# Copies and additions of finished banks put first, and the start reordered, in a two-layer graph kernel

### What is the reference?

```python
# layer 0: Chebyshev hops of order 2, both matrices are adj
h = maximum(layernorm(x), 0)
x1 = einsum('bnf,nw->bwf', h, A)
x2 = 2 * einsum('bnf,nw->bwf', x1, A) - h      # the same two hops again for A2 = A
x = x + relu(stack([h, x1, x2, x1, x2]).reshape(b, n, -1) @ Theta1 + bias)
# layer 1: graph attention
h = maximum(layernorm(x), 0)
g = h @ w
e = leaky_relu((g @ a_src)[:, :, None] + (g @ a_dst)[:, None, :], 0.2)
x = x + softmax(where(adj > 0, e, -inf)) @ g
```

### What does the change do?

In every piece the copies of finished banks on ScalarE and the additions on VectorE go ahead of the calls for projections. In front, before the loop of pieces: the zero mask on GpSimd is 16 columns wide, not 512, and the order of rounding and masks there is another; the norms of tile 1 come between the sums of Theta and their split in high and low parts; ht of tile 1 is copied ahead of z2 of tile 0; several of VectorE's calls change places; and a projection is issued in two halves, with the transposes and the plain half of a tile ahead of the fp32r half of the one before in places.

```diff
@@ gpsimd, front
-            nc.gpsimd.tensor_scalar(mask[:, 0, :], zeros, 0.0, None, ALU.is_gt).then_inc(zeros_ready, 1)
+            nc.gpsimd.tensor_scalar(mask[:, 0, 0:16], zeros[:, 0:16], 0.0, None, ALU.is_gt).then_inc(zeros_ready, 1)
 
             high_h(0)
             pool.wait_ge(zeros_ready, 2)
             first_high(0)
-            make_mask(0)
             first_high(1)
             high_h(1)
+            make_mask(0)
+            first_high(2)
             make_mask(1)
-            first_high(2)
             make_mask(2)
@@ scalar
             copy_ht(0, PS_T)
             normalise(1)
+            copy_ht(1, PS_T)
             deviation(2)
             keep_z2(0)
-            copy_ht(1, PS_T)
...
             for s in range(1, LAST + NT):
+                for n in (0, 7):
+                    for m in range(TILES):
+                        if done_slot(n, m) == s:
+                            copy_product(n, m)
                 for j in range(JOBS):
                     if project_slot(j) == s:
                         copy_ht(j, PS_T)
...
                 if s < LAST - 3:
                     high(s + 3)
-                for n in (0, 7):
-                    for m in range(TILES):
-                        if done_slot(n, m) == s:
-                            copy_product(n, m)
@@ vector
                 nc.vector.tensor_tensor(t_cat[:, 2, :], th[:, 0, :], t_cat[:, 0, :], ALU.subtract).then_inc(set_up, 1)
+
+            def split_thetas():
+
                 dve.wait_ge(set_up, 4)
...
             sum_thetas()
             norms(1)
+            split_thetas()
             low_h(0)
             stats_a(2)
-            low(0)
-            stage_z0(0)
-            norms(2)
             dve.wait_ge(w_done, 1)
             nc.vector.tensor_copy(w_t, ps[:, PS_W, 0:D]).then_inc(set_up, 1)
+            norms(2)
+            stage_z0(0)
             low_h(1)
-            low_part(0, 0)
             dve.wait_ge(w_done, 2)
             nc.vector.tensor_copy(w_ext[:, D:D + 2], ps[:, PS_W, 0:2]).then_inc(set_up, 1)
+            low_part(0, 0)
+            low(0)
             stats_a(3)
-            low(1)
             stage_z0(1)
             norms(3)
+            low(1)
...
             for s in range(1, LAST + NT):
-                for j in range(JOBS):
-                    if project_slot(j) == s - 1:
-                        stage_z0(j)
                 for n in range(PRODUCTS):
                     for m in range(TILES):
                         if n % 7 and done_slot(n, m) == s:
                             add_product(n, m)
+                for j in range(JOBS):
+                    if project_slot(j) == s - 1:
+                        stage_z0(j)
@@ tensor
-            def project_a(j):
+            def project_plain(j):
...
+            def project_r(j):
+
                 pe.wait_ge(ht_lo_ready, j + 1)
...
             transposes(0, PS_T)
-            project_a(0)
+            project_plain(0)
             transposes(1, PS_T)
             pe.wait_ge(w_in, 3 * DMA)
             nc.tensor.transpose(ps[:, PS_W, 0:D], w_ext[:, 0:D], ident[:, :]).then_inc(w_done, 1)
-            project_a(1)
+            project_r(0)
             pe.wait_ge(set_up, 8)
             nc.tensor.matmul(ps[:, PS_W, 0:2], w_t, a_cols, start=True, stop=True).then_inc(w_done, 1)
+            project_plain(1)
+            project_r(1)
             transposes(2, PS_T)
             chunk(0)
-            project_a(2)
+            project_plain(2)
+            project_r(2)
...
-                        project_a(j)
+                        project_plain(j)
+                        project_r(j)
```

### What did one profiled run look like?

One profiled execution on the slowest core, in us unless ns is written; L12 is line 12 of the kernel. 1 busy time (PEld: TensorE's weight loads), 2 busy tenths in 40 slices (PEclk: granted clock), 3 DMA queues, 4 the chain that ended last, 5 costly groups with the idle time before them and its releaser, 6 DMA issues.

```text
span 1237.6 us, 21798 instructions
## 1 busy us (share of the span) xinstructions
PE 1216.6 (98%) x7972; PEld 1101.1 (89%) x7972; DVE 931.7 (75%) x1553; ACT 464.3 (38%) x1028; POOL 410.0 (33%) x412
## 2 busy tenths in 40 slices
PE   7999999999999999999999999999999999999998
PEld 6888888888888888888888889999999999999998
DVE  7756779976756657966788979968777777777774
ACT  6877764323332343663355775340101010101101
POOL 6642247666554587335124344310000000000000
PEclk9999999999999999999999999999999999999999
DMA  7976568989988779949768899314122130404011
GB/s 194 261 212 192 187 227 280 315 284 188 277 291 272 238 208 236 281 154 265 194 211 278 298 317 320 116 61 136 36 102 87 50 111 26 136 0 136 0 35 34
DMA packets 216787, 224.26 MB, mean 181 GB/s; under 512 B 79808, under 2 KB 148320, under 8 KB 215680
## 3 DMA queue, kind: packets, MB, share of 16 engines
q1 hardware_dynamic: 204432, 182.04, 51.3%
q0 software_dynamic: 12272, 41.18, 8.9%
HBM read 147.39 MB, written 67.39 MB: 174 GB/s over the span
## 4 chain that ended last, share of the span: by engine, by line
PE 95%; DVE 1%; issue 1%; POOL 1%; ACT 0%; DMA 0%; DVEq 0%; POOLq 0%; ACTq 0%
PE ps L1393 37%; PE ps L1374 16%; PE ps L1375 16%; PE ps L1376 16%; PE ps L1327 2%; PE ps L1291 2%; PE ps L1302 2%; PE ps L1314 1%; PE ps L1316 1%; PE ps L1315 1%; POOL mask L584 1%; PE ps L1463 1%; DMA z_scratch<-z_st 0%; DVE nmr L1028 0%; DVE blocks L989 0%
## 5 line engine op out<-in xcount | busy, mean ns | idle before, releaser
L1393 PE MATMUL ps<-g,wt 128*128 128x129 f32 (+1 forms) x4032 | 456.8, 276 | 0.0
L1393 PEld LDWEIGHTS ps<-g,wt 128*128 128x128 f32 x4032 | 454.0, 192 | 1.6 <-issue 0.2
L1374 PE MATMUL ps<-parts,a_hi 128*128 128x512 f32 x896 | 355.5, 397 | 6.2 <-ACT blocks L730 4.5
L1376 PE MATMUL ps<-parts,a_lo 128*128 128x512 f32 x896 | 350.4, 391 | 0.0
L1375 PE MATMUL ps<-parts,a_hi 128*128 128x512 f32 x896 | 350.4, 391 | 0.0
L931 DVE TENSOR_TENSOR a_lo<-a_raw,a_hi 128x512 fp32r<-128x512 f32 x224 | 187.0, 836 | 122.7 <-ACT a_hi L724 121.9
L724 ACT ACTIVATE a_hi<-a_raw 128x512 fp32r<-128x512 f32 x221 | 139.4, 631 | 277.8 <-PE ps L1376 273.2
L1374 PEld LDWEIGHTS ps<-parts,a_hi 128*128 128x128 f32 x896 | 169.1, 189 | 40.3 <-issue 6.5
L1376 PEld LDWEIGHTS ps<-parts,a_lo 128*128 128x128 f32 x896 | 168.9, 188 | 35.9
L1375 PEld LDWEIGHTS ps<-parts,a_hi 128*128 128x128 f32 x896 | 169.3, 189 | 32.3
L1103 DVE SCALAR_TENSOR_TENSOR wt<-a_raw,rq,mt 128x2048 f32<-128x2048 f32 x64 | 149.4, 2349 | 44.1 <-PE ps L1393 44.1
(11 more groups left out here) (112 smaller groups left out, 1046.5 us busy)
## 6 DMA issues: line engine op xcount, KB each, us to landing
a_raw<-in_adj SPq DMA_DIRECT2D x160, 256.0 KB, 4.1
xt<-in_x SPq DMA_DIRECT2D x64, 256.0 KB, 3.9
z_scratch<-z_st POOLq DMA_DIRECT2D x64, 256.0 KB, 3.6
zin<-z_scratch SPq DMA_DIRECT2D x64, 256.0 KB, 4.0
sum_scratch<-a_raw SPq DMA_DIRECT2D x64, 256.0 KB, 4.2
a_raw<-sum_scratch SPq DMA_DIRECT2D x64, 256.0 KB, 4.3
xt<-in_adj SPq DMA_DIRECT2D x48, 256.0 KB, 4.5
g<-g_scratch SPq DMA_DIRECT2D x8, 1040.0 KB, 7.9
```

Of the source, the lines that this page charges most:

```text
L1374: nc.tensor.matmul(acc(n, m), a_hi[:, q, mm, :], hi, start=k == 0, stop=False)
L1376: last = nc.tensor.matmul(acc(n, m), a_lo[:, q, mm, :], hi, start=False, stop=k == TILES - 1)
L1393: last = nc.tensor.matmul(ps[:, t // PER, col:col + GC], wt[:, u, P * t:P * (t + 1)], g[e][:, jj * NW + u, 0:GC], start=opens, stop=True, ...
```

### How long did it take before?

| | |
|---|---|
| time, median of 3 runs | 1239.81 us (1238.69 to 1240.23) |
| profiled execution, its own time | 1239.31 us |
| span in its profile | 1237.6 us |
| TensorE busy | 1216.6 us, 98% |
| VectorE busy | 931.7 us, 75% |
| ScalarE busy | 464.3 us, 38% |
| GpSimd busy | 410.0 us, 33% |
| mean granted TensorE clock | 0.997 |

### What was expected?

TensorE, busy 1216.6 of 1237.6 us, was taken to set the end. Copy waits with their clock 7.7, additions 1.2 and front 2.0 sum to 10.9 us; with 0.6 kept back, 1229.5 us (range 1226.0 to 1234.5).

### Did it help?

The kernel now needs 0.89% less time.

The changed kernel takes 1228.7 us (median of 6 runs, 1227.81 to 1229.87), against 1239.85 us before, measured beside it. The ratio is 0.9911, with a 95% interval of 0.9900 to 0.9922: about 11 us, or 0.9%, faster. The profiled execution took 1228.0 us, its span is 1226.3 us and its mean granted clock 0.999.

A forecast was written before the change was run, and what follows sets the result against it.

The forecast's parts named there:

- The waits for copies: First 200 us: TensorE's two waits for ScalarE's copy of a finished bank, 4.5 us in all, should both go.
- The clock behind them: After each copy wait: granted clock 0.72 over 6 us (1.7 us) and 0.63 over 4 us (1.5 us), expected back.
- The additions: VectorE's additions ahead of z0's staging should end TensorE's 1.5 us wait for L978; counted as 1.2 us.
- The hedge of 0.3 us: On VectorE's additions: the wait to be ended is 1.5 us, but the prediction counted only 1.2.
- The front: Before chunk 0: shorter zero mask, earlier norms, copies and low_h open it at 17.6 instead of 19.64, 2.0 us.
- 0.6 us kept back for new waits on h_lo: Deducted from the 10.9 us sum for new short h_lo waits, since ScalarE's work nearly fills a piece there.

### Why was the prediction right?

The prediction was 1229.5 us (1226.0 to 1234.5), 0.94 for faster; 1228.7 us was measured, beside 1239.85 before. The main cause is the one it named: TensorE twice stood idle for 2.27 us because ScalarE's copies of finished banks stood behind work that a projection had to release, and in the traced execution it then ran at a low clock each time. In the changed kernel's trace both waits are gone (2.43 + 2.44 us) and so are the slow stretches behind them (1.66 + 1.68 us), 8.2 of 11.3 us. With the copies alone moved, the chunks behind them gained the same 8.24 us in the trace, and the kernel took 1232.96 us beside 1239.8.

- **The waits for copies, predicted 4.5 us.** The chunks behind them gained 2.43 and 2.44 us. It was right to look at what releases each call ahead of the copies rather than at how busy ScalarE is (38% over the span): in that piece the first of them was released only by the projection that ended as the bank was wanted. What the copies delay, ht, was there 2.7 us before the projection that needs it.
- **The clock behind them, predicted 3.2 us.** It measured 1.66 + 1.68 = 3.34 us in the two traces. That the idle wait is the cause was an assumption, and it holds: with 9 matmuls of 0.22 us put into each idle wait, and the bank opening as late as before, chunk 9 followed chunk 8 after 5.60 us in place of 7.17. With 18 in each wait the banks opened 1.5 us later still, twice, and yet the kernel took 1240.17 us beside 1239.8: about 2.6 us came back. What the prediction did not see is that this term is a chance. Four traces keep the two waits as they were; of their eight waits six are followed by a low clock (7.1 to 7.2 us to the next chunk) and two by a full one (5.6 us). Of the eight places in the four traces where the waits were removed or filled, none is. By this count the term is nearer to 6/8 of 3.3 us over many runs, an estimate of 2.5 us that agrees with the 2.6.
- **The additions, predicted 1.2 us.** With them alone moved the trace won 1.63 us at chunk 24, and the kernel took 1238.43 us beside 1239.8. The hedge of 0.3 us was not needed: z0's staging had slack. This wait of 1.5 us was followed by a full clock in all six traces that have it.
- **The front, predicted 2.0 us, and 0.6 us kept back for new waits on h_lo.** In the traces the gain to chunk 0 was 2.43 us, but 0.86 us of it was gone by chunk 7, so 1.57 us stayed; 1.4 was predicted for the front less what was kept back. The reason given for the latter was wrong in part: ScalarE's moved copies brought no new wait. The loss sits before them, between chunks 1 and 2, and comes also with the new front alone. The larger part of it is a short wait for h_lo, behind a mask on GpSimd that waits 1.57 us for an adjacency tile while the DMA engines are full.
- **A term that the prediction left out.** The front has a clock of its own. In five of the six traces with the old order on VectorE and ScalarE in front, TensorE ran at a low clock somewhere between 12 and 20 us, and chunk 0 came 0.15 to 2.1 us later than in the sixth, which the prediction read; how much of that is the clock and how much data that came late is not separated. In the two traces with the new order the clock there was full. So the new front was worth more than its 1.57 us over many executions: alone it took 1237.69 us beside 1239.8, about 2 us less.

The terms that the runs showed, each with an interval of its own, add up to the measured 11 us: 4.9 for the waits, 2.6 for the clock behind them, 1.4 to 1.6 for the additions and 2 for the front. So the closeness is mostly not luck, but in part it is: the prediction took the clock behind the copies as certain, some 0.6 us too much, and counted the front by one trace, some 0.5 us too little, and the two nearly cancel.

The Trainium skill, "TensorE: Matmul & The Clock Gate", Part 1 ("The HAM clock gate"), names two states of the clock of an array, 1.2 GHz when idle or cold and 2.4 GHz when busy, says that the slow one is the default and activity releases it, and says that the number of slow matmuls differs from run to run of one kernel. The traces agree: in the slow stretches the 128x512 matmuls start 0.43 us apart and in the others 0.23, the clock of 0.72 being a mean over both, and the same idle wait was followed by the slow rate six times in eight.

### What carries over to other kernels?

In a fixed order of calls, put first what needs only work that is already finished and opens a buffer for the engine that sets the end; put behind it whatever waits for that same engine. Price an idle gap of TensorE at its own length plus the slow stretch that may follow, here 2.3 + 1.6 us, and read the granted clock in narrow windows: the mean of 0.997 hid 3.3 us. One trace shows one draw of such a term, so look at several before it is counted as sure. A gain at the very start is worth only what the transfers behind it can keep up with.

### What did the runs show of the hardware that was not expected?

- Nine matmuls added in straight code in each of two places made a loop 800 us later stop twice, 4.4 and 5.0 us, with 19 more packets of 16 KB on the instruction queue and a clock of 0.57 and 0.58 behind the stops: about 14.5 us in all, so that the kernel was 10.8 us slower in spite of the 3.15 us won, as much as the whole change wins. Eighteen added in each of the same places did not. An edit far ahead of a loop can so outweigh what it is for; that it does so by moving the loop's code in the program is inferred.
- GpSimd began its first operation behind the memset of `scaled` only at 9.2 to 10.4 us, 7.8 to 9.0 us after the memset's end, and at another time in each trace. Six traces name nothing that it waited for and two name the transfer of an adjacency tile, which this operation does not read; what held it is not shown.
